# Where the last store of a stage is waited for, and how a stage's semaphores are cleared

**Profile.** One profiled execution on the slowest core, in us unless ns is written; L12 is line 12 of the kernel. 1 busy time (PEld: TensorE's weight loads), 2 busy tenths in 40 slices (PEclk: granted clock), 3 DMA queues, 4 the chain that ended last, 5 costly groups with the idle time before them and its releaser, 6 DMA issues. The chain is left out here.

```text
span 2599.8 us, 45102 instructions
## 1 busy us (share of the span) xinstructions
PE 2423.9 (93%) x15688; PEld 2115.7 (81%) x15688; DVE 1913.2 (74%) x4704; ACT 1283.1 (49%) x2867; POOL 340.3 (13%) x331
## 2 busy tenths in 40 slices
PE   4999999999999999999998999987999999769997
PEld 2999999999999999999997788864766776658887
DVE  4777777677777776777766777875777776459997
ACT  1555555555555555555554333324555555335552
POOL 4710000000000000000210233321222232110000
PEclk7999999999999999999999999996999999889999
DMA  4411112112121121121210011022010000121111
GB/s 137 147 60 65 60 49 76 56 49 75 49 76 49 49 76 56 49 75 49 100 65 25 27 53 52 26 61 70 31 43 32 32 31 19 47 71 35 53 37 45
DMA packets 83545, 146.83 MB, mean 56 GB/s; under 512 B 6448, under 2 KB 60096, under 8 KB 83280
## 3 DMA queue, kind: packets, MB, share of 16 engines
q1 hardware_dynamic: 79888, 133.49, 14.5%
q0 software_dynamic: 3520, 11.54, 1.5%
HBM read 61.02 MB, written 16.88 MB: 30 GB/s over the span
## 5 line engine op out<-in xcount | busy, mean ns | idle before, releaser
L647 ACT ACTIVATE att_probs<-att_probs,att_neg_top 128x128 f32<-128x128 f32 (+3 forms) x512 | 283.4, 555 | 265.8 <-DVE att_neg_top L736 262.9
L736 DVE CUSTOM_DVE_ANT_0 att_probs<-att_work,keep_causal 128x128 f32<-128x128 f32 (+3 forms) x512 | 227.5, 488 | 73.5 <-PE att_work L66 62.9
L71 DVE TENSOR_TENSOR att_probs_tl<-att_work,att_probs_th 128x384 fp32r<-128x384 f32 (+1 forms) x384 | 206.2, 593 | 4.4 <-ACT att_probs_th L659 4.4
L64 PE MATMUL att_proj<-moef_first_hTh,att_staged 128*128 128x512 f32 x512 | 200.2, 391 | 6.2 <-DVE moef_first_hTl L71 3.9
L66 PE MATMUL att_proj<-moef_first_hTh,att_staged 128*128 128x512 f32 x512 | 201.6, 394 | 0.0
L65 PE MATMUL att_proj<-moef_first_hTl,att_staged 128*128 128x512 f32 x512 | 201.4, 393 | 0.0
L627 ACT ACTIVATE att_qkTh<-att_proj 128x512 fp32r<-128x512 f32 x256 | 148.8, 588 | 85.2 <-PE att_proj L66 85.1
L659 ACT ACTIVATE att_probs_th<-att_work 128x384 fp32r<-128x384 f32 (+1 forms) x384 | 174.1, 533 | 23.5 <-PE att_work L531 23.5
L71 DVE TENSOR_TENSOR att_qkTl<-att_proj,att_qkTh 128x512 fp32r<-128x512 f32 x256 | 165.0, 683 | 16.9 <-ACT att_qkTh L627 16.9
L744 DVE TENSOR_SCALAR att_probs<-att_probs,att_inv_total 128x128 f32<-128x128 f32 (+3 forms) x512 | 170.9, 398 | 4.5
L531 PE MATMUL att_work<-keep_ident,att_probs 128*128 128x128 f32 x1280 | 163.9, 275 | 10.0 <-DVE att_probs L744 10.0
(11 more groups left out here) (529 smaller groups left out, 7196.8 us busy)
## 6 DMA issues: line engine op xcount, KB each, us to landing
att_staged<-moef_arena SPq DMA_DIRECT2D x128, 512.0 KB, 2.9
att_x_in<-in_x_dram SPq DMA_DIRECT2D x8, 512.0 KB, 5.8
att_raw<-in_wqk_dram POOLq DMA_DIRECT2D x16, 256.0 KB, 3.3
att_x_res<-in_x_dram SPq DMA_DIRECT2D x8, 512.0 KB, 4.8
x<-att_raw SPq DMA_DIRECT2D x8, 512.0 KB, 3.2
moe_residual<-x SPq DMA_DIRECT2D x8, 512.0 KB, 4.6
x<-moe_y SPq DMA_DIRECT2D x8, 512.0 KB, 3.2
x<-gla_t SPq DMA_DIRECT2D x8, 512.0 KB, 2.9
```

The costliest lines, as they stand in the source:

```text
L64: nc.tensor.matmul(out, still[0], moving[0], start=start, stop=False, **kw)
L71: return nc.vector.tensor_tensor(out, whole, high.bitcast(F32), ALU.subtract)
L647: nc.scalar.activation(row, row, ACT.Exp, bias=neg_top[:, i:i + 1], scale=-1.0, accum_out=total[:, i:i + 1]).then_inc(exp_done.sem, 1)
L736: nc.vector.tensor_tensor_reduce(out=probs[:, off[i]:off[i + 1]], in0=work[:, bank, col:col + n], in1=keep["causal"][:, S - n:S], scale=-s ...
```

**Old kernel.**

| | us |
|---|---|
| time, median of 3 runs | 2604.85 (2604.53 to 2606.43) |
| the profiled execution, its time | 2601.43 |
| the profiled execution, its span | 2599.8 |
| busy: TensorE, weight loads | 2423.9 (93%), 2115.7 |
| busy: VectorE, ScalarE, GpSimd | 1913.2, 1283.1, 340.3 |
| last store of attention, MoE, GLA, sparse FFN issued at | 1423.73, 1755.02, 2279.70, 2595.19 |
| first TensorE instruction of MoE, GLA, sparse FFN at | 1428.81, 1759.78, 2286.73 |

**Computes.**

```python
mod = (_silu(L0_c) @ L0_wmod).reshape(L0_c.shape[0], 6, 1, -1)
sa, ca, ga, sb, cb, gb = ...
h = _layernorm(x) * (1 + ca) + sa
x = x + ga * _L0_attn_ref(h, ...)      # causal attention, 16 heads -> x1
h = _layernorm(x) * (1 + cb) + sb
x = x + gb * _L0_ffn_ref(h, ...)       # mixture of experts, top 4 of 128 -> x2
mod = (_silu(L1_c) @ L1_wmod).reshape(...)
h = _layernorm(x) * (1 + ca) + sa
x = x + ga * _L1_attn_ref(h, ...)      # gated linear attention and FFN -> x3
h = _layernorm(x) * (1 + cb) + sb
x = x + gb * _L1_ffn_ref(h, ...)       # FFN with 2:4 sparsified hidden -> out
return x
```

**Patch.** The waits for the last stores of attention, MoE and GLA leave the ends of those stages and stand early in SyncE's program of the following stage. Their semaphores are allocated once, outside the stages. The tiles that these stores read are placed so that the next stage does not write them early: in attention two tiles change places in the order of allocation, the MoE result is allocated outside the stage, and the second GLA lane stores from a tile of the GLA front. The waits at the end of modulation and of the sparse FFN stay, and so does that for the first GLA lane. In the clearing block, semaphores with neighbouring numbers are cleared by one instruction over their range, on four engines in place of five.

```diff
--- before.py
+++ after.py
@@ -93,14 +93,21 @@
 
 
         self.body.close()
+        numbers = sorted(s.num for s in self.sems)
+        runs = []
+        for n in numbers:
+            if runs and runs[-1].stop == n:
+                runs[-1] = range(runs[-1].start, n + 1)
+            else:
+                runs.append(range(n, n + 1))
         with self.nc.Block() as block:
             def clear(part):
                 def run(eng):
-                    for s in self.sems[part::5]:
-                        eng.sem_clear(s)
+                    for r in runs[part::4]:
+                        eng.sem_clear(r)
                 return run
 
-            for n, engine in enumerate((block.sync, block.gpsimd, block.scalar, block.vector, block.tensor)):
+            for n, engine in enumerate((block.sync, block.gpsimd, block.scalar, block.vector)):
                 engine(clear(n))
 
     def counted(self, name, per, credit=0):
@@ -296,11 +303,11 @@
         w_qk, hT = front.arena, front.hT
         w_v = [m.sb(f"w_v{i}", [P, PAIRS, KD, 2 * DH], F32R) for i in "hl"]
         w_o = [m.sb(f"w_o{i}", [P, NH, D], F32R) for i in "hl"]
+        x_res = m.sb("x_res", [P, TILES, D])
+        whole_hT = m.sb("whole_hT", [P, KD, S])
         raw = m.sb("raw", [P, 4, 512])
         staged = m.sb("staged", [P, 2, 4, KD * P], F32R)
         x_in = m.sb("x_in", [P, TILES, D])
-        x_res = m.sb("x_res", [P, TILES, D])
-        whole_hT = m.sb("whole_hT", [P, KD, S])
         gate = m.sb("gate", [P, D])
         qkT = [m.sb(f"qkT{i}", [P, 2, S], F32R) for i in "hl"]
         v = [m.sb(f"v{i}", [P, TILES, 2 * DH], F32R) for i in "hl"]
@@ -352,7 +359,7 @@
         z_low = m.counted("z_low", 1)
         o_done = m.counted("o_done", 1)
         y_done = m.counted("y_done", 1, credit=1)
-        y_stored = m.counted("y_stored", 16, credit=16)
+        y_stored = keep["x1_stored"]
 
         y = raw[:, 0:2, :].rearrange("p w (t d) -> p (w t) d", t=2)
         block = m.begin()
@@ -410,7 +417,6 @@
                 batch(b, b == 0, b == B - 1)
             sp.wait_ge(y_done.sem, y_done.done(B - 1))
             sp.dma_start(tokens(io["x1"], B - 1), y).then_inc(y_stored.sem, 16)
-            sp.wait_ge(y_stored.sem, y_stored.done(B - 1))
 
         @block.gpsimd
         def _(pool):
@@ -946,7 +952,7 @@
         low(self.nc, self.hT[q][1][:], self.whole_hT, self.hT[q][0][:]).then_inc(self.ready.sem, 1)
 
 
-def moe_stage(nc, io, keep, front, following):
+def moe_stage(nc, io, keep, front, following, y):
 
 
 
@@ -979,7 +985,6 @@
         sh_silu = m.sb("sh_silu", [P, 2, S])
         sh_hid = m.sb("sh_hid", [P, 2, S])
         sh_hT = [m.sb(f"sh_hT{i}", [P, 2, S], F32R) for i in "hl"]
-        y = m.sb("y", [P, TILES, D])
         gu = m.ps("gu", [P, 2, 2, 512])
         route_ps = m.ps("route_ps", [P, 512])
         mixed_ps = m.ps("mixed_ps", [P, 512])
@@ -1015,7 +1020,7 @@
         o_done = m.counted("o_done", 1)
         link_y = m.counted("link_y", 1)
         y_done = m.counted("y_done", 1, credit=1)
-        y_stored = m.counted("y_stored", 16, credit=16)
+        y_stored = keep["x2_stored"]
         xin = NormedInput(nc, m, io, keep, "x1", 0, CB, SB, o_ps[:].rearrange("p t d -> p (t d)").rearrange("p (k s) -> p k s", k=KD), lambda pe, b: None, front.hT)
         block = m.begin()
 
@@ -1030,6 +1035,8 @@
             def store(b):
                 wait_apart(sp, y_done.sem, y_done.after(b, 1))
                 sp.dma_start(io["x2"][bass.ds(b * S, S), :].rearrange("(t p) d -> p t d", p=P), y[:]).then_inc(y_stored.sem, 16)
+
+            sp.wait_ge(keep["x1_stored"].sem, keep["x1_stored"].done(B - 1))
 
             def body(b, q, first, last):
                 if last:
@@ -1044,7 +1051,6 @@
 
             in_batches(sp, body)
             store(B - 1)
-            sp.wait_ge(y_stored.sem, y_stored.after(B - 1, 16))
 
         @block.gpsimd
         def _(pool):
@@ -1400,6 +1406,7 @@
         self.nc, self.io, self.m = nc, io, m
         entries = [("gk_w1", KD * 16), ("g_q", KD * 128), ("g_k", KD * 128), ("g_vg", KD * 512)]
         self.w = SplitWeights(nc, m, io, entries, None, ())
+        self.last_y = m.sb("last_y", [P, TILES, D])
         self.pre = lent.sb("pre", [P, TILES, D])
         self.rows = lent.sb("rows", [P, 2, D])
         self.area = lent.sb("area", [P, 8192])
@@ -1499,7 +1506,8 @@
                 made = front if q == 0 else None
                 self.pre = made.pre if made else m.sb(n + "pre", [P, TILES, D])
                 self.rows = made.rows if made else m.sb(n + "rows", [P, 2, D])
-                self.h0, self.t1 = (m.sb(n + k, [P, TILES, D]) for k in ("h0", "t1"))
+                self.h0 = m.sb(n + "h0", [P, TILES, D])
+                self.t1 = front.last_y if q else m.sb(n + "t1", [P, TILES, D])
                 self.gate = m.sb(n + "gate", [P, 1, D])
                 t23 = m.sb(n + "t23", [P, 2048])
                 self.t2, self.t3 = t23[:, 0:1024], t23[:, 1024:2048]
@@ -1583,7 +1591,7 @@
                 self.down_done = m.counted(n + "down_done", ki)
                 self.sum_done = m.counted(n + "sum_done", 1, credit=1)
                 self.y_done = m.counted(n + "y_done", 1, credit=1)
-                self.y_stored = m.counted(n + "y_stored", 16, credit=16)
+                self.y_stored = keep["x3_stored"] if q else m.counted(n + "y_stored", 16, credit=16)
 
         lanes = [Lane(q) for q in range(2)]
         w = SplitWeights(nc, m, io, entries, lanes[1].area[:, 8192 - sum(n for _, n in entries):], ())
@@ -1643,6 +1651,7 @@
             sp.dma_start(gnorm[:], io["gnorm"].to_broadcast([P, hv])).then_inc(small_loaded, 16)
             load_input(lanes[1], 0)
             w.load(sp)
+            sp.wait_ge(keep["x2_stored"].sem, keep["x2_stored"].done(B - 1))
             for now, back, coming, later in steps():
                 if now:
                     load_residual(*now)
@@ -1653,8 +1662,7 @@
                 if now and now[1] + 1 < B // 2:
                     sp.wait_ge(now[0].x1_done.sem, now[0].x1_done.done(now[1]))
                     load_input(now[0], now[1] + 1)
-            for ln in lanes:
-                sp.wait_ge(ln.y_stored.sem, ln.y_stored.done(B // 2 - 1))
+            sp.wait_ge(lanes[0].y_stored.sem, lanes[0].y_stored.done(B // 2 - 1))
 
         @block.gpsimd
         def _(pool):
@@ -2513,6 +2521,7 @@
             sp.dma_start(raw_down, io["sp_down"]).then_inc(down_loaded, 16)
             load(1)
             load_residual(0)
+            sp.wait_ge(keep["x3_stored"].sem, keep["x3_stored"].done(B // 2 - 1))
             for b in range(B + 3):
                 if b + 2 < B:
                     load(b + 2)
@@ -2789,13 +2798,17 @@
                 "mod": k.sb("mod", [P, 2, MODS * KD, B])}
         Apart.passed = k.sem("passed")
 
+        for n in ("x1", "x2", "x3"):
+            keep[n + "_stored"] = k.counted(n + "_stored", 16, credit=16)
         keep["raw_loaded"] = [k.counted(f"raw_loaded{n}", 16) for n in range(4)]
         modulation_stage(nc, io, keep)
         left, right, lent, bridge = ExitStack(), ExitStack(), ExitStack(), ExitStack()
         moe_front = MoeFront(nc, Alloc(nc, left, "moef"))
         attention_stage(nc, io, keep, moe_front)
         gla_front = GlaFront(nc, io, Alloc(nc, right, "glaf", "right"), Alloc(nc, lent, "glal", "right"))
-        moe_stage(nc, io, keep, moe_front, gla_front)
+        with ExitStack() as rows:
+            moe_y = Alloc(nc, rows, "moey", "right").sb("rows", [P, TILES, D])
+            moe_stage(nc, io, keep, moe_front, gla_front, moe_y)
         left.close()
         spf_front = SpfFront(nc, io, keep, Alloc(nc, bridge, "spff"), gla_front.w.halves)
         gla_stage(nc, io, keep, gla_front, spf_front)
```

**Outcome.** New time over old: 0.9955, so close to no change.

| | before | after |
|---|---|---|
| time, median of 6 runs, us | 2604.69 (2599.03 to 2607.46) | 2591.52 (2587.95 to 2597.02) |
| ratio to before | | 0.9955, 95% interval 0.9943 to 0.9967 |
| profiled execution: time, span, us | 2601.43, 2599.8 | 2590.72, 2589.1 |

The kernel became faster by 0.45%, which is 11.7 us of 2604.69, and by the ends of the interval 8.6 to 14.8 us.

A forecast was written before the change was run, and what follows sets the result against it. Serial gaps at stage ends, made of store landings, barriers and clearing, were taken as the bound. Landings 7.5, clears 5 and clock 1.5 us summed to 14 us off 2604.85 us, giving 2591 us, between 2584.5 and 2596.5.

The forecast's parts named there:

- landings: At three stage ends, moving SyncE's waits of 2.5, 2.6 and 2.5 us behind the next stage's start removes about 7.5 us.
- clears: At stage ends, fewer clears at 0.11 us each save 2.5 us after GLA, 0.4 to 0.8 us after four others.
- the clock: In the gap after attention, 4 us in place of 7.6 us may escape some half speed: 1.5 of possible 6 us.
- What bounds the kernel there: At stage ends nothing overlaps; serial gaps of 5.1 us after attention and 7.0 us after GLA come off almost one for one.
- The way to the other side: Block ends wait for DMAs anyway, ranges cost as their members, delayed loads cost 1 us: 2606 us; chance of slower 0.01.

**Why the prediction was right, and the term that was wrong.**

The forecast was 2591 us, from 7.5 us for landings, 5 us for clears and 1.5 us for the clock. The kernel took 2591.52 us. The main cause of the gain is that each stage end was a serial stretch with two avoidable pieces in it: SyncE's wait of some 2.5 us for the landing of the last store, and the clearing of the stage's semaphores one by one, 2.8 us after GLA. Both went away almost one for one. A gap is counted here from the issue of a stage's last store to TensorE's next matmul, or to the end of the span; the gaps after attention, MoE, GLA and the sparse FFN summed to 21.5 us before and to 9.2 us after. That the median came within 1 us of the forecast is luck: the six times of the kernel after spread over 9 us, and one of the three terms had the wrong sign.

**What bounds the kernel there: right.** In the gap after GLA no compute engine worked for 7.03 us; it is 1.78 us now, and the next stage starts that much earlier.

**Landings, 7.5 us: right.** SyncE waited 2.5, 2.6 and 2.5 us for stores of 512 KB to land before the engines could meet. With the waits alone moved, the gaps fell by 7.7 us and the time by 8 us (ratio 0.9969, 0.9957 to 0.9982). The new waits in the following stages do not appear among SyncE's waits; GLA's last store lands 2.9 us after its issue, and its wait stands behind five more issues. The Trainium skill, "DMA: Bandwidth & Descriptors", section "Rules for kernel authors", advises the same: issue a transfer early and wait on its semaphore late. Its section "Anatomy of one DMA — SWDGE (gpsimd) path" puts the fixed part of one transfer at about 2.0 us, for transfers of GpSimd's kind; with its 436 GB/s this gives an estimate of 3.2 us for 512 KB. The last stores of the three stages, issued by SyncE, landed after 2.9 to 3.2 us in the two traces, a little less or the same.

**Clears, about 5 us: right.** The estimate of 0.11 us for each came from the difference of two gaps over 17 clears counted in the source; the trace has 6 clears on TensorE after attention and 25 after GLA, which makes it 0.10 us by the same working. The starts of TensorE's 25 clears after GLA lie 0.117 us apart, and with each of TensorE's clears done three times the gap after GLA grew by 0.119 us for each clear added. With the ranges alone the gaps fell by 4.8 us and the time by 5 us (ratio 0.9981, 0.9966 to 0.9995). The prediction took the clears as equally dear on all engines; in fact TensorE set the length, and VectorE (0.084 us), ScalarE, GpSimd and SyncE were done before it. It did not matter, since a range is one instruction. Leaving TensorE out, without ranges, shortened the gaps by 0.4 us only.

**Clock, 1.5 us gained: wrong.** The step reasoned that a gap without matmuls of 4 us in place of 7.6 us might escape part of the half-speed stretch after it. By the prediction's own terms, 2.5 us for the landing and 0.4 to 0.8 us for clears, that gap should have become 4.3 to 4.7 us; it became 4.78 us. The clock fell in it 2.3 us after attention's last matmul, and MoE's first 5.2 us ran at a granted 0.50 as before. After GLA, idle time fell from 10.84 to 5.59 us, and the half-speed stretch after it became longer, not shorter. The windows view of the kernel before from the first matmul of the sparse FFN (stretch, its length, busy us of TensorE, weight loads, VectorE, ScalarE and GpSimd, granted clock, DMA share, GB/s):

```profile
2286.70:2289.50 2.80, 2.77 (x7) 2.20 (x8) 0.00 (x0) 0.00 (x0) 0.00 (x0) 0.50 0.59 156
2289.50:2292.00 2.50, 2.50 (x12) 2.07 (x11) 0.24 (x1) 0.60 (x1) 0.00 (x0) 0.97 1.01 383
```

The same stretches in the kernel after:

```profile
2275.70:2278.50 2.80, 2.79 (x7) 2.23 (x8) 0.00 (x0) 0.00 (x0) 0.00 (x0) 0.50 0.91 236
2278.50:2281.00 2.50, 2.50 (x8) 2.00 (x7) 0.00 (x0) 0.00 (x0) 0.00 (x0) 0.56 1.04 407
```

In the second stretch TensorE did 12 matmuls before and 8 after: the granted clock was full again 2.9 us after the first matmul before, 5.0 us after it now. The 13th matmul of the stage began 4.20 us after the first before and 5.15 us now, and that delay still stood when TensorE came back from its first pause in the stage, 15.66 against 16.62 us after the first matmul. The sparse FFN, from its first matmul to its last store, was 1.2 us longer (309.6 against 308.5 us). The other four kernels show the same link at the start of the stage, though no run isolates it: half-speed stretches of 5.6 us (the moved store waits alone), 5.4 us (the ranges alone), 4.2 us (the kernel before with TensorE clearing each of its semaphores three times) and 4.0 us (the kernel before with four engines clearing one by one, without TensorE) put that return at 16.59, 16.59, 16.23 and 16.18 us. The whole stage took 310.6, 310.3, 310.4 and 309.0 us in them, so the clock at the start is not the whole of its variation. The Trainium skill, "TensorE: Matmul & The Clock Gate", section "Part 1: The HAM clock gate (the "warmup" mystery)", says that the moment of the change varies with when the first matmul falls, by 0.5 us either way. The traces agree that it varies, 2.9 to 5.6 us in six kernels, with no order by the length of the gap; the spread is wider than the page's, and for this kernel the traces decide.

After MoE the step's idea did come true in part. The pause without matmuls fell from 7.40 to 3.97 us, the clock was still full until 0.8 us after TensorE's restart, and GLA's first eight transposes took 1.22 us in place of 1.94 us. GLA's next matmul came 2.35 us after the first in place of 2.81 us, and the whole stage, from first matmul to last store, was 0.2 us shorter. MoE was 0.28 us and the sparse FFN 1.2 us longer, so the three stages behind the shortened gaps took 1.2 us more together, not 1.5 us less.

**Why the total still met the forecast.** Landings and clears were forecast at 12.5 us. In the two profiled executions the gaps gave 12.3 us and the clearing after modulation another 0.4 us, 12.7 us; the span fell by 10.7 us. The 2.0 us between are, but for rounding, the sparse FFN's 1.2 us, 0.35 us in attention, 0.28 us in MoE, and 0.5 us in the modulation stage, less 0.2 us in GLA. Differences of this size also stand between executions without any edit in a stage: attention took from 1384.8 to 1388.1 us in six kernels. The medians differ by 13.2 us and the ratio gives 11.7 us, so the clock term of 1.5 us is below what the times can tell; the traces tell it.

**The way to the other side** had the block's end wait for transfers by itself and a range cost as much as its members. After GLA all engines now meet 0.8 us after the issue of a store that lands 2.9 us after it, and the dearest of the four ranges takes 0.302 us for what was 2.8 us.

**What to carry to other kernels.**

Where all engines meet, look for what the last one to arrive is waiting for: every microsecond taken out there comes off the end, and two such pieces add up. A wait for a store can stand in the next stage if the tile it reads outlives the stage. Price a row of small control instructions by the distance of their starts on the engine that ends last, not by their durations. Do not count on a shorter pause to keep TensorE's clock up: of three shortened pauses one did, at the start of GLA, and two did not.

**What the runs showed of the hardware.**

- Clears of single semaphores start 0.117 us apart on TensorE and 0.084 us on VectorE, though one lasts 0.056 and 0.054 us; on GpSimd and ScalarE 25 intervals took 1.8 and 1.9 us, on SyncE 1.4 us.
- A clear of a range lasts longer than that of one semaphore, on GpSimd 0.166 to 0.302 us where one takes 0.044 us, but far less than its members one by one: after GLA four ranges cover 128 semaphores in 0.3 us. The traces do not show how many semaphores each range held.
- TensorE's granted clock fell to half during every pause without matmuls of 4.78 to 16.8 us after attention, MoE and GLA in six kernels. In the one shorter pause, 3.97 us after MoE in the kernel after, it stayed full until 0.8 us after the restart. After GLA it was full again 2.9 to 5.6 us after the first matmul.
